# A graph layer on one core: rows of eight scatters and eight gathers, gathers six units ahead instead of five

## What was changed

`ROW` goes from 1 to 2 and `AHEAD` from 5 to 6. GpSimd issues the scatters of units v and v + 1, eight in a row, and then the gathers of units v + 6 and v + 7, eight in a row. Before the first scatter it issues the gathers of six units. The waits of each scatter and gather, the number of DMAs and the single rows of SyncE and ScalarE are as they were.

```diff
-AHEAD = 5
-ROW = 1
+AHEAD = 6
+ROW = 2
```

## The computation

```python
w  = (silu(silu(emb(edge_length) @ mlp_w0 + b0) @ mlp_w1 + b1) @ mlp_w2 + b2)   # per edge, 4 x 32
ss = (s @ W_up0)[src] ; vv = (v @ W_up1)[src]                                   # gathered rows of x
m0 = w[:, 0] * ss ; m1 = w[:, 1] * ss * Y1 ; m2 = w[:, 2] * vv ; m3 = w[:, 3] * (vv . Y1)
msg = segment_sum(concat(m0, m3 | m1, m2), dst, 50000)
out = concat(msg_s @ W_out0, msg_v @ W_out1) / 16
x   = layernorm(x + out)
```

## Where the time went without the edit

| | before |
|---|---|
| time, median of 3 runs | 1394.34 us (1384.75 to 1394.4) |
| the profiled execution's own time | 1392.85 us |
| its span | 1390.0 us |
| granted TensorE clock, mean | 0.802 |
| GpSimd (POOL) busy | 990.6 us (71%), 792 instructions |
| TensorE (PE) busy | 947.4 us (68%) |
| VectorE (DVE) busy | 698.9 us (50%) |
| ScalarE (ACT) busy | 536.4 us (39%) |
| indirect scatters L603 | 391, mean 1586 ns |
| indirect gathers L573 | 375, mean 978 ns |
| single-row DMAs of L380 | 1408 on SyncE's queue, 640 on ScalarE's |

### Profiler output for the unedited kernel

How to read it: one execution, slowest core, us unless ns; L and a number is a source line. 1 busy time by engine, 2 the same in 40 slices (tenths; PEclk the granted TensorE clock), 3 DMA queues, 4 the chain that set the end, 5 groups by cost and what they waited for, 6 DMA issues and landing times.

```text
span 1390.0 us, 31319 instructions
## 1 busy us (share of the span) xinstructions
PE 947.4 (68%) x6210; PEld 886.4 (64%) x6210; DVE 698.9 (50%) x2916; ACT 536.4 (39%) x1416; POOL 990.6 (71%) x792
## 2 busy tenths in 40 slices
PE   2777776866777567776576766766667756776882
PEld 1777766765766566676576666756567646666781
DVE  6744433555555354556345535635535544464753
ACT  5323322343443334433333443443343424344452
POOL 5578887787687576687577767768668865777885
PEclk7888987888888787878678877788777877788786
DMA  6566566433343443444244343334435433434444
GB/s 186 143 153 150 125 149 152 87 68 64 84 93 63 104 94 59 85 94 91 57 87 114 38 106 90 63 85 91 89 58 117 91 63 78 97 54 106 108 79 84
DMA packets 84974, 132.17 MB, mean 95 GB/s; under 512 B 17308, under 2 KB 69935, under 8 KB 84133
## 3 DMA queue, kind: packets, MB, share of 16 engines
q0 software_dynamic: 68304, 50.25, 27.0%
q1 hardware_dynamic: 14506, 78.09, 16.0%
q10 hardware_dynamic: 1963, 1.71, 0.4%
HBM read 78.35 MB, written 77.24 MB: 112 GB/s over the span
## 4 chain that ended last, share of the span: by engine, by line
issue 27%; SPq 25%; PE 14%; ACTq 7%; POOL 7%; another core or an unknown queue 6%; ACT 6%; DMA 5%; DVE 1%; POOLq 1%; DVEq 0%
SPq L380 17%; ACTq L380 5%; POOL acc L603 5%; PE ps_sum L730 4%; SPq L376 3%; DMA acc<-msg,index 3%; POOL sender L573 2%; PE ps_wts L717 2%; PE ps_up L710 2%; SPq L477 2%; PE ps_msg L742 2%; DMA out_dram<-normed 2%; PE ps_hid L701 2%; ACT normed L899 1%
## 5 line engine op out<-in xcount | busy, mean ns | idle before, releaser
L603 POOL DMA_INDIRECT acc<-msg,index x391 | 620.1, 1586 | 258.8 <-issue 213.9
L573 POOL DMA_INDIRECT sender<-in_x_dram,index x375 | 366.9, 978 | 128.8 <-issue 105.9
L1149 DVE TENSOR_TENSOR wts<-ps_wts,bias 128x512 f32<-128x512 f32 x98 | 67.7, 691 | 441.0 <-PE ps_wts L717 277.1
L730 PEld LDWEIGHTS ps_sum<-same,mid 128*128 128x128 f32 x1568 | 264.6, 247 | 10.5 <-DVE mid L1164 0.8
L730 PE MATMUL ps_sum<-same,mid 128*128 128x128 f32 x1568 | 270.4, 330 | 0.7 <-DVE mid L1164 0.7
L742 PE MATMUL ps_msg<-outw,sumT 128*128 128x64 f32 x1568 | 199.6, 280 | 34.7 <-ACT sumT L827 23.8
L742 PEld LDWEIGHTS ps_msg<-outw,sumT 128*128 128x128 f32 x1568 | 193.3, 199 | 37.6 <-ACT sumT L827 26.0
L827 ACT COPY sumT<-ps_sum 128x512 f32<-128x512 f32 x196 | 115.0, 587 | 225.6 <-remote 118.6
L701 PE MATMUL ps_hid<-hid,mlp 128*128 128x256 f32 x196 | 84.3, 520 | 160.0 <-ACT hid L852 94.8
L899 ACT ACTIVATE normed<-total,shift,rstd 128x128 f32 x392 | 157.3, 481 | 87.2 <-DMA out_dram<-normed 66.8
L710 PE MATMUL ps_up<-up,senderT 128*128 128x128 f32 x784 | 153.7, 357 | 42.2 <-ACT senderT L846 23.2
(11 more groups left out here) (144 smaller groups left out, 1042.0 us busy)
## 6 DMA issues: line engine op xcount, KB each, us to landing
acc<-in_x_dram SPq DMA_DIRECT2D x40, 625.0 KB
total<-acc SPq DMA_DIRECT2D x30, 832.0 KB
out_dram<-normed SPq DMA_DIRECT2D x29, 832.0 KB
by_row<-in_x_dram SPq DMA_DIRECT2D x1408, 0.5 KB
by_row<-in_x_dram ACTq DMA_DIRECT2D x640, 0.5 KB
acc<-msg,index POOLq DMA_INDIRECT x391
sender<-in_x_dram,index POOLq DMA_INDIRECT x375
out_dram<-normed ACTq DMA_DIRECT2D x1, 832.0 KB
```

The source lines that it names most:

```text
L573: pool.indirect_dma_start(sender[:, u % SRING, i, :], None, x, bass.IndirectOffsetOnAxis(ap=index[:, u, 0, i:i + 1], axis=0)).then_inc(fet ...
L603: pool.indirect_dma_start(acc, bass.IndirectOffsetOnAxis(ap=index[:, v, 1, i:i + 1], axis=0), msg[:, v % RING, i, :], None, compute_op=ALU.add
L730: mm = pe.matmul(ps_sum[r][:, i, h, :], mid[:, b, 2 * r + i, P * h:P * (h + 1)], same[:, b, 2 * r + i, :], start=True, stop=True)
```

## Measured

New time over old: 1.1206, so slower.

The changed kernel takes 1556.6 us (median of 10 runs, 1548.28 to 1560.82) against 1388.7 us for the kernel before in the same comparison, a ratio of 1.1206 with a 95% interval of 1.1175 to 1.1237. The profiled execution has a span of 1553.3 us, 163.3 us more than the 1390.0 us of before.

A forecast was written before the change was run, and what follows sets the result against it. The prediction took GpSimd as the limit, except where SyncE's single rows and the late output store hold it up. From 1394 us it took 3 us for fewer changes and 5 us for order: 1386 us, within 1368 to 1404 us.

The forecast's parts named there:

- Fewer changes between scatters and gathers: Middle of the span: rows of two units remove 49 changes of about 0.13 us, some 6 us; about 3 us counts.
- GpSimd's waits for late messages should shrink: Even units' scatters come about 5 us later, giving messages more time; with the start, 5 us off.
- The output store and SyncE's single rows limit the middle: GpSimd idled 8.19 us before one scatter, behind a late store; in such stretches its savings become idle time.
- Four more gathers fit in before the first scatter: Start: they fill the 7.19 us GpSimd waited before its first scatter; with shorter message waits, 5 us off.
- both order effects: Shorter GpSimd waits for late messages and four more gathers at the start, together 5 us off.
- The strongest way to slower, 1412 us: While x copies load DMA engines, some 8 rows might wait 2 us each; slower by over 1%: chance 0.17.

## Afterwards

### Why the prediction was wrong

**The main cause.** The change made rows of eight gathers out of rows of four. While GpSimd issues indirect gathers back to back, 1.25 us apart, and up to 8.8 us after the last one's start, TensorE's completion signals reach ScalarE and VectorE late. In a row of four the longest such wait of ScalarE (the profile files them as "remote") was 5.9 us, in a row of eight 10.8 us; together they grew from 237.6 to 455.4 us. TensorE, ScalarE and VectorE work as a chain, so all three stand, the message of a row's second unit comes late, and GpSimd idles before the row's fifth scatter, 10.02 us in one row of the middle. There the late signals aren't all of it: ScalarE also issues 12 single rows, 4.84 us, before it copies the message. GpSimd's idle time before scatters grew by 171.3 us, the span by 163.3 us. With rows of eight kept and a 0.54 us memset after each gather the remote waits fell to none and the kernel took 1425.3 us, 1.009 times before instead of 1.121 times, although GpSimd had 206 us more to do. With one scatter and one gather in turn it took 1286.65 us.

**The lower clock isn't the cause.** The granted TensorE clock fell from 0.802 to 0.777 and TensorE's busy time rose by 33.4 us. But the kernel with memsets had a clock of 0.777 and 1030.7 us of TensorE's busy time, more than the changed kernel's 980.8 us, and lost under 1%.

**Fewer changes between scatters and gathers save about 6 us of GpSimd's time, and half of that counts.** The saving came, somewhat larger: busy time fell by 9.4 us. It is small beside the rest, and the other half of the step can't be read from a kernel that lost 163.3 us elsewhere.

**GpSimd's waits for late messages should shrink, since an even unit's scatter comes later.** This is the step that failed, in sign and in size; with the start it was counted as 5 us gained. It took the pace of TensorE's side as given and counted only when messages are asked for. But the order of GpSimd's own instructions sets that pace: the waits before scatters grew by 171.3 us. With the gathers eight units ahead instead of six the time was still 1543.2 us, so lead wasn't what was short.

**The output store and SyncE's single rows limit the middle.** In the kernel before, ScalarE stood 87.2 us before `normed`, 66.8 us of it for the store. In the changed kernel this fell to 20.8 us, none of it for the store; another limit lay above it. It comes back when the signals are in time: with one scatter and one gather in turn, 129.5 us of ScalarE's waits end by the store. The limit was real, but it was taken for the only one beside GpSimd. The kernel before already had 118.6 us of `sumT` waiting for "remote", on one core with no other core to wait for, and the prediction passed over them.

**Four more gathers fit in before the first scatter.** They did, but nothing was gained there. The last of them is over at 49.61 us, ahead of 51.75 us, where the first scatter stood before. The first scatter now starts at 54.88 us, since it waits for its message and no longer for the copy of x:

```profile
48.66 0.95 POOL L573 DMA_INDIRECT sender<-in_x_dram,index  x1 [1.50 <-DMA sender<-in_x_dram,index]
54.88 1.64 POOL L603 DMA_INDIRECT acc<-msg,index  x1 [5.28 <-ACT msg L838]
```

With the gathers six units ahead and rows of one unit the kernel took 1376.79 us against 1388.03 us, 11 us less, more than the 5 us that were counted for both order effects together. Its first scatter starts at 54.44 us, so the gain isn't at the start; it comes from the lead in the rest of the kernel, and how isn't shown.

**The strongest way to slower, 1412 us: a scatter in a row of eight waits for the landing of the one four before.** The side was right and the cause wrong. Waits that end by a landed scatter rose from 0.9 to 24.4 us in the whole run, 15 waits of at most 3.4 us. That is about a seventh of the growth, and the kernel with memsets kept 22.3 us of them without the loss.

**Not the engines' access to data.** ScalarE's copies of `sumT` took a mean of 587 ns before and after, and VectorE's `wts` 691 ns; what grew is the time for which they wait for TensorE's signals. Gathers of 64 instead of 512 bytes per index left the time at 1545.94 us and ScalarE's remote waits at 458.4 us. The Trainium skill, "SBUF — State Buffer", section "SBUF: two separate sides", says that engine ports and DMA ports are disjoint and that DMAs and compute instructions don't slow each other there. As to the durations and the bytes this case agrees.

**What stays open.** Which path TensorE's signals share with the issue of gathers isn't shown, nor whether the signal alone is late or the end of the matmul's write with it. Whether the memset helps by the wider spacing or by breaking the sequence isn't shown either, and that kernel was run once. Rows of scatters alone were not tried beyond those in these kernels; eight in a row beside spaced gathers did no harm.

### What to carry to other kernels

Don't put indirect gathers back to back on GpSimd while TensorE feeds other engines: alternate them with scatters or other GpSimd work, even if each change between gather and scatter costs under 0.1 us (1.02 against 0.94 us for a gather, 1.62 against 1.57 us for a scatter). Gathers in rows of 1, 2, 4 and 8, all six units ahead and with scatters in rows of the same length, gave 0.924, 0.952, 0.992 and 1.121 of the time before. A wait filed as "remote" or "an unknown queue" on a single core is worth following: look at when the instruction that it waits for ended, and at what GpSimd issued in between.

### What the runs showed of the hardware

- TensorE's signals arrive late during a row of gathers: a transpose done at 607.34 us released its reader at 616.41 us. The last late one comes up to 8.8 us after the start of the row's last gather (rows of eight), up to 6.7 us after it in rows of four.
- The delay goes with how gathers are issued, not with their size: 512 and 64 bytes per index gave 455.4 and 458.4 us of remote waits on ScalarE. It came with rows of gathers 1.25 us apart, and not with gathers 1.65 us apart with a memset between them.
- SyncE's single-row DMAs slow down in the same stretch: 10 rows in 11.96 us, against 16 rows in 6.47 us where GpSimd was waiting.
- Eight scatters in a row caused no such delay: the kernel with memsets has them and no remote wait.
